# ScalarE's copy of unit 2's second product put ahead of GELU and the down matrix, and one pair of x tiles loaded by GpSimd's queue

## The chip, the cores and the metric

The kernel runs on one core of one Trainium2 chip. The metric is device time in microseconds of one execution. The kernel before has a median of 968.74 us over three runs (968.30 to 969.22).

## What is computed

A conditioned mixing step, then a feed-forward block with 4-bit weights, and a residual. `x` is 32 x 64 x 512, so 2048 tokens of width 512; the inner width is 4096; every matrix is stored as 4-bit codes in int32 words with one float scale per block of 32.

```python
w = cond_weights[conditions]                    # 32 samples, 64x64 each
h = einsum('bct,bcd->bdt', x, w)                # hidden state, 2048 tokens x 512
gate = h @ dequant(gate_W).T                    # 512 -> 4096
up   = h @ dequant(up_W).T
inter = gelu_tanh(gate) * up
out = x + inter @ dequant(down_W).T             # 4096 -> 512
```

## The kernel before, in words

**Tiles.** `acc` holds all of x as 16 tiles of 128 tokens (two samples each) and takes the output sums in place. `load_x(engine, k)` (line 294) loads the pair of tiles 2k and 2k+1, 512 KB, and counts on `x_loaded[k]`. The 64x64 matrices of the samples lie in `mix`: for tiles 4 to 7 they are loaded directly by SyncE (samples 8 and 10) and ScalarE (9 and 11 to 15) with `load_mix`, for the others by 12 indirect loads on GpSimd's queue (`gather`, line 371).

**Start.** TensorE multiplies x by the matrices in the order of `H_ORDER` (line 79): tiles 4 and 5 (need `x_loaded[2]`), 0 and 1 (`x_loaded[0]`, gathered matrices), then a transposition of the scales' maxima (`turn_max`, line 1158), 6 and 7 (`x_loaded[3]`), 2 and 3, and after them the tiles of the second half. SyncE issues in the order of lines 339 to 354: the pair 2, the matrices of samples 8 and 10 (after a wait for the clamped sample numbers), the pair 0, three loads of scales, the pairs 3 and 1, then the packed weights. GpSimd makes two index patterns (lines 365 to 369), then waits for `row_made` and gathers.

**Units.** The inner width goes in 16 blocks of 256, the tokens in two halves; unit u is block u // 2 and half u % 2. From unit 2 on TensorE forms each unit's gate and up by a seven-product scheme: `UNIT_ORDER` (line 59) interleaves products (GATE, n), (UP, n) with the eight down tiles k of the unit before. Each entry of `UNIT_ORDER` is six matmuls of 128x512. Every operand is split into a high and a low half-precision part, hence three matmuls a term (lines 1081 to 1083).

**Who waits for whom in unit 2.** Products 1, 6 and 7 share one pair of PSUM banks. ScalarE copies them to `part` with `keep_product(u, n)` (line 556), and TensorE may begin product 6, 7 and 4 only when the copy of 1, 6 and 7 is done (line 1098). VectorE's `sum_of` (line 843) adds other banks to the copies; `gelu` (line 562) runs on ScalarE; `inter` (line 850, VectorE) multiplies by up; `inter_hi` (line 575, ScalarE) and `inter_lo` (line 862, VectorE) split the result; `add_down` (line 868, VectorE) adds a down tile into `acc`. There are two PSUM banks for down tiles, so down tile k may start only when `add_down` of tile k-2 is done (line 1144). The weights of the next block are prepared beside this: `turn` on VectorE, `down_hi(i, c)` (line 544) on ScalarE (two operations, the high part and a scaled copy), then `down_lo(i, c)` (line 430) on GpSimd. Unit 2 also prepares the last operands of the second token half: `difference_of(1, T1..T4)` on VectorE (line 815), `hidden_hi(1, ...)` on ScalarE and `hidden_lo(1, ...)` on GpSimd.

The order on each engine is written out by hand: ScalarE's for unit 2 in lines 651 to 693, VectorE's in lines 978 to 1042 (there: add_down 1, turn, `inter(2, C11)`, `difference_of(1, T3)`, `mask`, `scale_units`, add_down 2, `inter_lo(2, C11)`, `difference_of(1, T4)`, shift, add_down 3, `sum_of(2, C22)`, turn, add_down 4, `inter(2, C22)`, turn, `inter_lo(2, C22)`, `inter(2, C21)`, add_down 5), GpSimd's in lines 480 to 492 (`down_lo(1, 0)`, `down_lo(1, 1)` end the list of unit 1; then `scale(2, GATE, 0)` and `scale(2, GATE, 1)`, four `hidden_lo`).

Of the kernel before, what the change touches and what calls it, by code (L numbers as in the profile page):

```python
# [82 lines left out]
def build(nc, x, itok, cond_w, gate_q, gate_s, up_q, up_s, down_q, down_s, out):  # L83
# [14 lines left out]
    with ctx:  # L98
# [159 lines left out]
        def quad(u, q):  # L258
            return QUADS * u + (QUAD if u >= 2 else FIRST_QUAD)[q] + 1
# [6 lines left out]
        def half(i, kind, stage):  # L266
            return 2 * kind + stage if i == 0 else 6 + 8 * (i - 1) + 3 * kind + stage
# [4 lines left out]
        def piece(i, kind, c):  # L272
            return 6 * i + 2 * kind + c

        def col(i, kind, c):
            return w_col[:, piece(i, kind, c) % 4, :]
# [17 lines left out]
        def load_x(engine, k):  # L294
            tiles = slice(k * 2, k * 2 + 2)
            engine.dma_start(acc[:, tiles, :], x_tok[tiles].rearrange("t p h -> p t h")).then_inc(x_loaded[k], 16)

        def load_packed(engine, i, kind):
            words, scale = ((gate_q, gate_s), (up_q, up_s), (down_q, down_s))[kind]
            run = 2 if kind == DOWN else KC  # L300
            for g in range(G):
                to = slice(g * R, (g + 1) * R)
                if kind == DOWN:
                    w_from = words[:, i * (2 * G * HP) + g * 2 * HP:i * (2 * G * HP) + (g + 1) * 2 * HP]
                    s_from = scale[:, i * (2 * G) + g * 2:i * (2 * G) + (g + 1) * 2]
                else:
                    w_from = words[i * 2 * P:(i + 1) * 2 * P, g * KC * HP:(g + 1) * KC * HP]
                    s_from = scale[i * 2 * P:(i + 1) * 2 * P, g * KC:(g + 1) * KC]
                engine.dma_start(packed[to, kind, :].rearrange("r (b w) -> r b w", w=run * HP),
                                 w_from.rearrange("(b r) w -> r b w", r=R)).then_inc(packed_loaded[kind], 16)  # L310
                engine.dma_start(scales[to, kind, :].rearrange("r (b k) -> r b k", k=run),
                                 s_from.rearrange("(b r) k -> r b k", r=R)).then_inc(packed_loaded[kind], 16)

        def load_mix(sequencer, engine, b):
            tile, side = b // 2, b % 2
            sample = sequencer.value_load(held_first[0:1, b:b + 1], min_val=0, max_val=SAMPLES - 1)
            engine.dma_start(mix[side * C:(side + 1) * C, tile, :],
                             cond_w[bass.ds(sample, 1)].rearrange("o c d -> (o c) d")
                             ).then_inc(mix_loaded[tile - 4], 16)
# [3 lines left out]
        @block.sync  # L323
        def _(sp):
            sp.dma_start(who_first[:, :], itok.rearrange("(o b) -> o b", o=1)).then_inc(who_first_loaded, 16)

            def load(i, kind):

                if i:
                    sp.wait_ge(shift_done, 6 * (i - 1) + 2 * kind + 2)  # L330
                    sp.wait_ge(scale_done, 3 * (i - 1) + kind + 1)
                load_packed(nc.sync, i, kind)

            def load_scales(kind):
                sp.dma_start(all_scales[:, kind, 0:SCALES],
                             (gate_s, up_s, down_s)[kind].rearrange("(p n) k -> p (n k)", p=P)
                             ).then_inc(scales_loaded[kind], 16)

            load_x(nc.sync, 2)
            sp.wait_ge(who_first_held, 1)  # L340
            for b in (8, 10):
                load_mix(sp, nc.sync, b)
            load_x(nc.sync, 0)
            load_scales(GATE)
            load_scales(UP)
            load_scales(DOWN)
            load_x(nc.sync, 3)
            load_x(nc.sync, 1)
            load_packed(nc.sync, 0, GATE)
            load_x(nc.sync, 4)  # L350
            load_packed(nc.sync, 0, UP)
            for k in (5, 6, 7):
                load_x(nc.sync, k)
            load_packed(nc.sync, 0, DOWN)
            for i in range(1, PAIRS):
                for kind in (GATE, UP, DOWN):
                    load(i, kind)
            for t in range(TT):
                sp.wait_ge(acc_done, TILES * (UNITS - 2) + t + 1)
                sp.dma_start(out_tok[t], acc[:, t, :]).then_inc(stored, 16)  # L360
            sp.wait_ge(stored, 16 * TT)

        @block.gpsimd
        def _(pool):
# [2 lines left out]
                               channel_multiplier=1).then_inc(chan_made, 1)  # L367
            pool.wait_ge(chan_made, 2)
            nc.gpsimd.iota(behind[:, :], [[1, P]], base=0, channel_multiplier=-1).then_inc(behind_made, 1)

            def gather(t, gathered):
                pool.indirect_dma_start(
                    out=mix[:, t, :], out_offset=None,
                    in_=cond_w.rearrange("s c d -> (s c) d"),
                    in_offset=bass.IndirectOffsetOnAxis(ap=row[:, t:t + 1], axis=0)
                ).then_inc(gathered, 16)
# [125 lines left out]
        def _(act):  # L502
# [41 lines left out]
            def down_hi(i, c):  # L544
                act.wait_ge(w_col_done, piece(i, DOWN, c) + 1)
                if i >= 2:
                    act.wait_ge(tile_done, TILES * 2 * (i - 1))
                to = (slice(None), i % 2, 0, slice(None), slice(c * 256, (c + 1) * 256))
                nc.scalar.activation(  # L549
                    w_down[to].rearrange("p k (b r) -> p k b r", r=R),  # L550
                    col(i, DOWN, c).rearrange("p (b k r) -> p k b r", k=2, r=R), ACT.Copy).then_inc(w_hi_done, 1)
                act.wait_ge(w_hi_done, half(i, DOWN, c + 1))
                nc.scalar.activation(w_down[:, i % 2, 2, :, c * 256:(c + 1) * 256], w_down[to], ACT.Copy,
                                     scale=1.0 / LO_UP).then_inc(w_small_done, 1)

            def keep_product(u, n):
                act.wait_ge(product_done, product(u, UP, n))

                act.wait_ge(inter_lo_done, quad(u - 1, {1: C11, 6: C12, 7: C22}[n]))
                nc.scalar.activation(part[:, :, KEPT_AT[n], :], both_banks(n), ACT.Copy).then_inc(kept_done, 1)  # L560
# [14 lines left out]
            def inter_hi(u, q):  # L575
                act.wait_ge(inter_done, quad(u, q))
                if u >= 2:

                    act.wait_ge(tile_done, TILES * (u - 1))
                source = first[:, :] if q == C21 else part[:, GATE, QUAD_AT[q], :]  # L580
                nc.scalar.activation(split[:, 0, u % 2, q, :], source, ACT.Copy,  # L581
                                     scale=1.0 / LO_UP).then_inc(inter_hi_done, 1)
# [68 lines left out]
            for u in range(2, UNITS):  # L651
                i = u // 2 + 1
                more = i < PAIRS
                even = u % 2 == 0
                keep_product(u, 1)
                if u == 2:
                    down_hi(1, 0)
                gelu(u, C11)
                if u == 2:
                    down_hi(1, 1)  # L660
                if u == 3:
                    weights_hi(i, GATE, 3)
                if more and not even:
                    weights_hi(i, UP, 1)
                keep_product(u, 6)
                inter_hi(u, C11)
                if more and not even:
                    weights_hi(i, UP, 2)
                keep_product(u, 7)
                if u == 2:  # L670
                    hidden_hi(1, T1)
                    hidden_hi(1, T2)
                if more and even:
                    weights_hi(i, GATE, 1)
                elif more:
                    weights_hi(i, UP, 3)
                gelu(u, C22)
                if u == 2:
                    hidden_hi(1, T3)
                    hidden_hi(1, T4)  # L680
                inter_hi(u, C22)
                gelu(u, C21)
                if more and even:
                    weights_hi(i, GATE, 2)
                elif more:
                    down_hi(i, 0)
                inter_hi(u, C21)
                gelu(u, C12)
                if more and even and u > 2:
                    weights_hi(i, GATE, 3)  # L690
                elif more and not even:
                    down_hi(i, 1)
                inter_hi(u, C12)
# [528 lines left out]
```

## Time and profile before

| what | us |
|---|---|
| median of three runs | 968.74 (968.30 to 969.22) |
| the profiled execution's own time | 968.65 |
| its span in the trace | 966.9 |
| TensorE busy (PE) | 954.9 |
| VectorE busy (DVE) | 740.6 |
| GpSimd busy (POOL) | 419.0 |
| ScalarE busy (ACT) | 376.0 |

The span is the time from the first to the last traced instruction; 1.75 us lie around it. PE is TensorE's matmul stream and PEld its weight loads, which run beside it; SPq, ACTq and POOLq are the issuing queues. Matmuls overlap: a row says 0.38 us for one, but the starts are 0.216 us apart. Busy shares are averages over the whole span; what a change in one place is worth is read from the waits there.

### The profile page before, as it was taken

The page shows a single profiled execution, that of the slowest core. Times are in us where ns is not written, and L with a number is a line of the kernel's source. Part 1 is how long each engine was busy: PE and PEld are TensorE (multiplying, and loading weights), DVE is VectorE, ACT ScalarE, POOL GpSimd, SP SyncE. Part 2 cuts the span into 40 slices and gives each one's busy share as a digit, 9 for nine tenths or more (in the row PEclk, how much of TensorE's full clock was granted, in tenths as well). Part 3 has the DMA queues.
Part 4 walks back from the last instruction along what each step waited for, and adds up shares of the span by engine and source line. Part 5 has one row for each costly group of instructions (what it writes and reads, how often), then busy time and mean ns, then how long its engine had stood idle before and what let it go on. Part 6 is the DMA issues. An engine that isn't in the chain of part 4 may idle for free.

```text
span 966.9 us, 12596 instructions
## 1 busy us (share of the span) xinstructions
PE 954.9 (99%) x4518; PEld 445.9 (46%) x4518; DVE 740.6 (77%) x950; ACT 376.0 (39%) x542; POOL 419.0 (43%) x369
## 2 busy tenths in 40 slices
PE   7999899999999999999999999999999999999998
PEld 7744344444444444444444444444444444444443
DVE  4979987777868778686877868687776868778546
ACT  2572443343334334343433333444333343433321
POOL 5468683452616344261534527144351724536000
PEclk9999999999999999999999999999999999999999
DMA  7501101110100111011011101101110010100013
GB/s 197 103 12 17 20 13 18 18 12 12 24 12 13 16 21 13 12 21 15 13 12 23 14 12 17 20 13 12 17 19 12 13 24 13 12 1 0 1 44 131
DMA packets 143216, 23.90 MB, mean 25 GB/s; under 512 B 138482, under 2 KB 138482, under 8 KB 143154
## 3 DMA queue, kind: packets, MB, share of 16 engines
q1 hardware_dynamic: 142290, 22.60, 13.3%
q8 instruction: 36, 0.59, 0.2%
q0 software_dynamic: 384, 0.39, 0.2%
q14 instruction: 26, 0.21, 0.1%
q10 hardware_dynamic: 480, 0.10, 0.1%
HBM read 18.87 MB, written 4.19 MB: 24 GB/s over the span
## 4 chain that ended last, share of the span: by engine, by line
PE 92%; DVE 2%; ACT 2%; issue 2%; DMA 1%; SPq 0%; DVEq 0%; ACTq 0%
PE bank L1081 30%; PE bank L1082 30%; PE bank L1083 30%; PE bank L1065 2%; DMA acc<-x 1%; DVE acc L871 1%; DVE shifted L727 0%; ACT hidden L519 0%; ACT split L581 0%; DVE w_col L772 0%; ACT hidden L522 0%; ACT hidden L512 0%; DVE part L860 0%; ACT part L560 0%; DVE h_full L835 0%
## 5 line engine op out<-in xcount | busy, mean ns | idle before, releaser
L1081 PE MATMUL bank<-hidden,w_hi 128*128 128x512 f16 x888 | 337.6, 380 | 2.8 <-ACT part L560 2.5
L1082 PE MATMUL bank<-hidden,w_hi 128*128 128x512 f16 x888 | 337.5, 380 | 0.0
L1083 PE MATMUL bank<-hidden,w_lo 128*128 128x512 f16 x888 | 337.3, 380 | 0.0
L871 DVE SCALAR_TENSOR_TENSOR acc<-bank,down_unit,acc 128x512 f32<-128x512 f32 x256 | 189.6, 741 | 83.6 <-PE bank L1083 82.3
L1081 PE MATMUL bank<-w_down,split 128*128 128x512 f16 x512 | 194.0, 379 | 0.0
L1082 PE MATMUL bank<-w_down,split 128*128 128x512 f16 x512 | 194.0, 379 | 0.0
L1083 PE MATMUL bank<-w_down,split 128*128 128x512 f16 x512 | 194.0, 379 | 0.0
L572 ACT ACTIVATE part<-part,gate_unit 128x512 f32<-128x512 f32 x90 | 64.7, 719 | 240.7 <-DVE part L848 240.7
L1081 PEld LDWEIGHTS bank<-hidden,w_hi 128*128 128x128 f16 x888 | 87.0, 98 | 114.6 <-ACT part L560 12.0
L1083 PEld LDWEIGHTS bank<-hidden,w_lo 128*128 128x128 f16 x888 | 87.1, 98 | 105.4 <-issue 1.1
L848 DVE TENSOR_TENSOR part<-bank,part 128x1024 f32<-128x1024 f32 x90 | 109.1, 1213 | 34.2 <-PE bank L1083 32.8
L1082 PEld LDWEIGHTS bank<-hidden,w_hi 128*128 128x128 f16 x888 | 87.1, 98 | 101.0 <-issue 0.8
L384 POOL TENSOR_TENSOR w_row<-codes,scale_now 128x512 f32<-128x512 f16 x92 | 97.7, 1081 | 80.6 <-DVE scale_now L746 80.6
L560 ACT ACTIVATE part<-bank 128x1024 f32<-128x1024 f32 x90 | 91.6, 1018 | 104.1 <-PE bank L1083 104.1
L400 POOL TENSOR_TENSOR w_sum<-w_col 128x256 f32<-128x256 f32 x30 | 28.1, 937 | 204.5 <-DVE w_col L772 204.3
L865 DVE SCALAR_TENSOR_TENSOR split<-split,part 128x512 f16<-128x512 f16 x96 | 88.9, 926 | 35.0 <-ACT split L581 34.5
L772 DVE STREAM_TRANSPOSE w_col<-w_row 128x512 f32<-128x512 f32 x96 | 92.8, 969 | 12.1 <-POOL w_row L384 11.9
L432 POOL TENSOR_TENSOR w_down<-w_col,w_down 128x512 f16<-128x512 f32 x32 | 36.9, 1154 | 135.9 <-ACT w_down L549 135.9
L424 POOL TENSOR_TENSOR w_lo<-w_sum,w_hi 128x1024 f16<-128x1024 f32 x30 | 72.0, 2400 | 33.9 <-ACT w_hi L529 33.8
L860 DVE SCALAR_TENSOR_TENSOR part<-part,inter_unit 128x512 f32<-128x512 f32 x90 | 74.7, 829 | 15.0 <-ACT part L572 9.5
L1081 PEld LDWEIGHTS bank<-w_down,split 128*128 128x128 f16 x512 | 50.1, 98 | 60.7 <-issue 0.3
L1083 PEld LDWEIGHTS bank<-w_down,split 128*128 128x128 f16 x512 | 50.1, 98 | 60.4
(98 smaller groups left out, 808.9 us busy)
## 6 DMA issues: line engine op xcount, KB each, us to landing
acc<-x SPq DMA_DIRECT2D x8, 512.0 KB, 5.0
packed<-L_ffn_gate_W_packed SPq DMA_DIRECT2D x64, 64.0 KB
packed<-L_ffn_up_W_packed SPq DMA_DIRECT2D x64, 64.0 KB, 2.0
packed<-L_ffn_down_W_packed SPq DMA_DIRECT2D x64, 64.0 KB, 2.3
out<-acc SPq DMA_DIRECT2D x16, 256.0 KB, 2.0
scales<-L_ffn_gate_scales SPq DMA_DIRECT2D x64, 4.0 KB
scales<-L_ffn_up_scales SPq DMA_DIRECT2D x64, 4.0 KB, 2.0
scales<-L_ffn_down_scales SPq DMA_DIRECT2D x64, 4.0 KB, 2.2
```

Source lines behind the costliest of these rows:

```text
L384: nc.gpsimd.tensor_tensor(w_row[:, c, :].rearrange("p (b i t) -> p t b i", t=2, i=HP), codes[:, :, c * 256:(c + 1) * 256].bitcast(F16).rea ...
L424: nc.gpsimd.tensor_tensor(lo[:, S1:S4 + 1], w_sum[:, :], hi[:, S1:S4 + 1], ALU.subtract).then_inc(w_lo_done, 1)
L560: nc.scalar.activation(part[:, :, KEPT_AT[n], :], both_banks(n), ACT.Copy).then_inc(kept_done, 1)
L572: nc.scalar.activation(part[:, GATE, QUAD_AT[q], :], part[:, GATE, QUAD_AT[q], :], ACT.Gelu_apprx_tanh, scale=unit).then_inc(gelu_done, 1)
L772: nc.vector.transpose(to, source).then_inc(w_col_done, 1)
L848: nc.vector.tensor_tensor(whole, both_banks(n), whole, ALU.add).then_inc(sum_done, 1)
L860: nc.vector.scalar_tensor_tensor(gate, gate, unit, up, ALU.mult, ALU.mult).then_inc(inter_done, 1)
L865: nc.vector.scalar_tensor_tensor(split[:, 1, u % 2, q, :], split[:, 0, u % 2, q, :], -LO_UP, source, ALU.mult, ALU.add).then_inc(inter_lo_ ...
L871: nc.vector.scalar_tensor_tensor(tile, down_bank(k), down_unit[:, u % 2:u % 2 + 1], tile, ALU.mult, ALU.add).then_inc(acc_done, 1)
L1081: nc.tensor.matmul(ps, a_hi, b_hi, start=(opens and n == 0), stop=False, skip_group_check=True)
L1082: nc.tensor.matmul(ps, a_hi, b_lo, start=False, stop=False, skip_group_check=True)
L1083: made = nc.tensor.matmul(ps, a_lo, b_hi_for_lo, start=False, stop=(n == len(terms) - 1), skip_group_check=True)
```

## The change

Two independent edits. SyncE no longer issues the pair 0 of x; GpSimd does, after its index patterns and ahead of its gathers. And in unit 2 alone ScalarE's list changes from (copy 1, down_hi 0, GELU of C11, down_hi 1, copy 6, inter_hi of C11, copy 7) to (copy 1, copy 6, GELU of C11, down_hi 0, inter_hi of C11, down_hi 1, copy 7). The order of the later units is as before (`more and not even` and `u > 2` leave it alone).

```diff
@@ block.sync
             for b in (8, 10):
                 load_mix(sp, nc.sync, b)
-            load_x(nc.sync, 0)
             load_scales(GATE)
@@ block.gpsimd
             nc.gpsimd.iota(behind[:, :], [[1, P]], base=0, channel_multiplier=-1).then_inc(behind_made, 1)
+            load_x(nc.gpsimd, 0)
@@ block.scalar, for u in range(2, UNITS)
                 keep_product(u, 1)
                 if u == 2:
-                    down_hi(1, 0)
+                    keep_product(u, 6)
                 gelu(u, C11)
                 if u == 2:
-                    down_hi(1, 1)
+                    down_hi(1, 0)
                 if u == 3:
                     weights_hi(i, GATE, 3)
                 if more and not even:
                     weights_hi(i, UP, 1)
-                keep_product(u, 6)
+                if u > 2:
+                    keep_product(u, 6)
                 inter_hi(u, C11)
+                if u == 2:
+                    down_hi(1, 1)
                 if more and not even:
                     weights_hi(i, UP, 2)
                 keep_product(u, 7)
```

## Rows read from the trace of the kernel before

**Rows 1.** The page's first part: busy time, share of the span, instructions.

```profile
PE 954.9 (99%) x4518; PEld 445.9 (46%) x4518; DVE 740.6 (77%) x950; ACT 376.0 (39%) x542; POOL 419.0 (43%) x369
```

**Rows 2.** The waits of PE over the whole span: total us, times, longest.

```profile
PE bank L1065 <- DMA split<-L_cond_weights: 2.6, 1, 2.6
PE bank L1081 <- ACT part L560: 2.5, 1, 2.5
...
PE bank L1065 <- DMA acc<-x: 0.5, 1, 0.5
PE bank L1051 <- DVE w_max L877: 0.4, 1, 0.4
```

**Rows 3.** The timeline of the start: start us, us, engine, line, operation, idle before.

```profile
1.17 0.42 SPq L296 DMA_DIRECT2D acc<-x  x1
...
3.77 1.12 POOL L372 DMA_INDIRECT split<-L_cond_weights,row  x1 [2.27 <-DVE row L707]
5.04 0.80 SPq L296 DMA_DIRECT2D acc<-x  x1
...
5.57 7.95 PE L1065 MATMUL bank<-split,acc 64*128 64x64 f32 x64 [2.58 <-DMA split<-L_cond_weights]
13.95 0.59 PE L1051 MATMUL bank<-identity,w_max 128*3 128x128 f32 x2 [0.42 <-DVE w_max L877]
...
15.04 2.13 PE L1065 MATMUL bank<-split,acc 64*128 64x64 f32 x16 [0.50 <-DMA acc<-x]
```

**Rows 4.** DMA: two slices (share and GB/s last), then issues with us to landing.

```profile
4.00:5.00 1.00, 0.00 (x0) 0.00 (x0) 0.00 (x0) 0.00 (x0) 0.89 (x1) 1.00 0.24 64
...
7.00:8.00 1.00, 1.00 (x13) 1.00 (x12) 0.00 (x0) 0.00 (x0) 0.69 (x2) 1.00 0.82 317
...
split<-L_cond_weights SPq DMA_DIRECT2D x2, 16.0 KB, 2.3
...
acc<-x SPq DMA_DIRECT2D x1, 512.0 KB, 7.6
```

**Rows 5.** The chain of work that ended last: one early 512-column matmul.

```profile
37.06 0.43 PE bank L1083
```

**Rows 6.** PE's timeline in unit 2.

```profile
105.88 0.38 PE L1083 MATMUL bank<-hidden,w_lo 128*128 128x512 f16 x1
...
107.17 0.38 PE L1083 MATMUL bank<-w_down,split 128*128 128x512 f16 x1
110.05 0.39 PE L1081 MATMUL bank<-hidden,w_hi 128*128 128x512 f16 x1 [2.50 <-ACT part L560]
...
125.60 0.38 PE L1081 MATMUL bank<-w_down,split 128*128 128x512 f16 x1
```

**Rows 7.** ACT's timeline in unit 2.

```profile
106.61 0.71 ACT L572 ACTIVATE part<-part,gate_unit 128x512 f32<-128x512 f32 x1
107.79 0.63 ACT L549 ACTIVATE w_down<-w_col 128x512 f16<-128x512 f32 x1 [0.48 <-DVE w_col L772]
...
108.99 1.01 ACT L560 ACTIVATE part<-bank 128x1024 f32<-128x1024 f32 x1
```

**Rows 8.** DVE's timeline in unit 2.

```profile
108.65 2.17 DVE L832 SCALAR_TENSOR_TENSOR h_full<-hidden,h_negative,h_full 128x1024 f32<-128x1024 f32 x1
110.74 0.68 DVE L735 TENSOR_SCALAR codes<-shifted 128x1024 uint16<-128x1024 uint16 x1
...
116.73 1.22 DVE L848 TENSOR_TENSOR part<-bank,part 128x1024 f32<-128x1024 f32 x1 [0.43 <-PE bank L1083]
...
124.54 0.74 DVE L871 SCALAR_TENSOR_TENSOR acc<-bank,down_unit,acc 128x512 f32<-128x512 f32 x1
```

**Rows 9.** POOL's timeline in unit 2.

```profile
106.11 1.16 POOL L432 TENSOR_TENSOR w_down<-w_col,w_down 128x512 f16<-128x512 f32 x1 [4.04 <-ACT w_down L549]
108.50 1.24 POOL L432 TENSOR_TENSOR w_down<-w_col,w_down 128x512 f16<-128x512 f32 x1 [1.22 <-ACT w_down L549]
...
116.47 4.23 POOL L443 TENSOR_TENSOR hidden<-h_full,hidden 128x1024 f16<-128x1024 f32 x2 [2.25 <-ACT hidden L519]
```

## The prediction

> **What bounds the kernel now.** First the page's busy shares: TensorE works 954.9 us of a 966.9 us span [rows 1], so only the 12 us in which it stands, and the rate of its matmuls, can be won. Next, the waits of TensorE: the first matrices (2.6 us), one wait for ScalarE's copy L560 (2.5), the x tiles (0.5) and the maxima of the scales (0.4) [rows 2]. Then the timelines around these. At the start TensorE multiplies four tiles from 5.57 on for 7.95 us, to 13.52, then stands, transposes maxima at 13.95, and stands again for the x pair 3 until 15.04 [rows 3]. In unit 2 the last matmul of down tile 2 starts at 107.17 and product 7 could start 0.22 later, at 107.39; it starts at 110.05 [rows 6], because the copy of product 6 runs from 108.99 to 110.00 [rows 7]. Its data were there at 106.26 [rows 6]; ScalarE was busy or waiting with GELU and the two down pieces [rows 7]. No stall after this one is large enough to matter. The rows also show who else is tight: VectorE is 77% busy over the span [rows 1], and in unit 2 it decides below.
>
> **Edit 1, the x pair 0.** *SyncE's queue.* It loses one issue of 0.80 us at 5.04 [rows 3]; everything behind it (three loads of scales, x pairs 3 and 1, packed weights) is issued 0.80 earlier. Pair 0 also leaves the transfers ahead of them: between 4 and 5 us the DMA engines are 24% busy, between 7 and 8 they are 82% busy at 317 GB/s [rows 4], so 512 KB cost about 524/386 = 1.4 us of a full queue. Pair 3, landed at 15.0 after 7.6 us [rows 3, 4], should land about 12.8; by the issue time alone, 14.2. The maxima come earlier too.
>
> *GpSimd's queue.* It takes one more issue, ahead of 12 gathers. Before the first gather it stands for 2.27 us [rows 3]. The nearest rows for the issue are 0.42 and 0.80 on SyncE's queue and 1.12 for a gather of 128 rows [rows 3]; pair 0 has 256 runs of 2 KB, so the ends are 0.4 and 2.24 us. I take 1.1, nearest to the gather, as it is the same queue. All of these fit in the idle time, so I cost it at nothing. Were it 1 us longer, the gathers would land 1 us later; the first is needed after the 4 us of tiles 4 and 5, at about 9.5, so that also costs nothing until it is several us long.
>
> *TensorE.* With pair 3 and the maxima there, the sequence is 5.57 + 7.95 + 0.59 = 14.11 instead of 15.04 [rows 3]: 0.93 us gained. Against it: pair 0 now moves while pair 2 (issued at 1.17 [rows 3]) and the first matrices move, and it is those that TensorE waits 2.6 us for [rows 2]. A matrix load takes 2.3 us to land in idle DMA and sits in the queue behind pair 2 [rows 4]. The delay is between 0 (the engines are 24% busy at 4 us) and 1.4 us (all of pair 0 ahead). I take 0.4, nearer to nothing, since the transfer of a GpSimd DMA begins when pair 2 is mostly through. **Edit 1: -0.5 us, ends -0.9 and +0.5.**
>
> The Trainium skill speaks against more than this ("DMA: Bandwidth & Descriptors", Issuing engines are not separate DMA queues): a DMA started from another engine runs on the same 16 engines and saves only the issuer's time. By that rule alone pair 3 would come at 14.2 and the edit would bring 0.8 less the delay, 0.4; the sum hardly moves.
>
> *Clock.* The half-precision products begin at 36 us, and the first 11 matmuls are 0.43 us apart [rows 5], the spacing of the 1.2 GHz level; later ones are 0.216 apart [rows 6], 2.4 GHz. Those 11 cost 2.4 us over the higher level. Where the rise falls against an earlier start is not to be read here; I take no change, ends -1 and +1 us.
>
> **Edit 2, ScalarE's order in unit 2.** *The stall.* Copy 6 can start at 106.30 and takes 1.01 [rows 6, 7], ends at 107.31, before 107.39. The 2.66 us stall is gone. What is late next?
>
> *ScalarE's others.* GELU starts at 107.22 instead of 106.61, ends about 107.93 [rows 7]; VectorE's inter came at 107.99, so no loss. down_hi(1, 0) moves to 107.83 from 105.41. inter_hi follows at 109.03 and down_hi(1, 1) at 109.55 instead of 107.79 [rows 7]. Copy 7 follows at 110.75 and is needed only at 115.2 (four entries of 1.295 us after 110.0).
>
> *GpSimd.* Its passes of down_lo ran at 106.11 and 108.50 [rows 9], each 0.70 after ScalarE's piece. They move to 108.53 and 110.25.
>
> *VectorE.* It decides the sum. Row L832 took 2.17 us from 108.65 [rows 8], exactly to 1.08 after GpSimd's pass ended at 109.74 [rows 9]. So I read it as an operation of 1.1 us that waited until the pass was through, 1.09 us. The first pass, at 106.11, met nothing: VectorE then did PSUM reads and a transposition, which are not delayed in this trace. After the change the first pass (108.53) takes exactly the place of the second, so L832 again ends at 110.82. The second pass arrives at 110.25, while L832 runs, and goes next, for 1.16 us from about 110.7; the mask that was to start at 110.74 [rows 8] waits until about 111.85. Less the 0.1 by which VectorE's operations overlap, VectorE is 0.98 late. Up to 116 nothing absorbs it. At 116.73 VectorE had waited 0.43 for TensorE [rows 8]; that slack is used up, but ScalarE's hidden_hi and GpSimd's two passes from 116.47 to 120.70 [rows 9] also start 0.98 later, and inter(2, C22) waits for their end. Ends: 0.47 and 0.98 late; I take 0.85, nearer to the latter because of those passes.
>
> *TensorE meets VectorE.* Down tile 7 needs add_down 5, which ended at 124.54 + 0.74 = 125.28 [rows 8]; the tile started at 125.60 [rows 6]. The slack was 0.32. Without the stall TensorE would come at 122.94 and stand until add_down 5 is done at 125.28 + 0.85 + 0.04 = 126.17: **0.57 us later than before.** The stall has moved to this place and grown. Later down tiles and copies are shifted by no more than this.
>
> The rule beside it is the Trainium skill's ("SBUF — State Buffer", Who interferes with whom): a VectorE instruction with two SBUF inputs, or in a 2-port mode, and a GpSimd instruction that reads SBUF block each other for the whole instruction, and whoever issues first goes first. By that rule, the trace agrees (2.17 us against 1.1). Without it the sum for edit 2 would be: VectorE 0.5 early from 116.73 on, tile 7 at 124.8, -0.8 us instead of +0.6.
>
> **Sum.** -0.5 (edit 1) + 0.6 (edit 2) + 0 (clock) = +0.1 on the profiled execution's 968.65 us, which is 0.09 below the median of 968.74. I forecast **968.7 us**. A measurement of this kernel can tell 0.2%, 1.9 us, from no change.
>
> **The rivals.**
> *A: no collision.* The mask gets ahead of the pass, or the passes are done in the gap. Then VectorE gains the 0.43 to 0.5 us that it waited at 116.73, tile 7 starts at 124.8, -0.8 us; with -0.5 to -0.9 of the start: 967.0 to 967.4. For it: the passes moved by other amounts than I reckon, since GELU or the inter before them is late. Against: the second pass arrives half a microsecond before the mask. With a clock that rises earlier it passes the 0.2% line. Chance 0.22.
> *B: the whole stall is won.* VectorE catches up before tile 7, by passes that fall elsewhere. -2.66 - 0.93 = -3.6: 965.1. Against: VectorE's rows at 108.65 and 110.74 have no idle time ahead of them [rows 8], and its add_down 5 is only 0.32 us ahead. Chance 0.12.
> *C: slower.* The place is VectorE between 110 and 125. If the delay does not stay one part of a pass but both of GpSimd's passes (1.16 and 1.24 [rows 9]) land on VectorE's path, add_down 5 is 2.4 late, tile 7 2.1 late; with a start that gains nothing because pair 0 delays the first matrices: 970.7. It decides against the kernel once add_down 5 ends after 126.2 in old time. For it: the one delay that the trace shows here, 1.09 us, is a whole pass, and more of VectorE's operations in this stretch read two SBUF operands. Against: it takes two more meetings than the old order has. Chance 0.12.
> The forecast keeps 0.54.
>
> **Numbers.** Forecast and A's larger part lie within 0.2%; B and about half of A, with the clock's +-1, are faster; C is slower. The forecast's own range is 967.4 to 969.8. The range of 8 in 10 reaches into A and most of C: 966.2 to 970.4.
>
> **What would show it.** In the start: the x pair 0 on GpSimd's queue near 1.5 us, its first gather still near 3.8; TensorE's first tile at 5.6 to 6.4; no gap between its four tiles and tile 6, at 14.1 to 14.5. In unit 2: no wait for L560 at product 7; a new wait of TensorE for VectorE's L871, near 2 to 3 us, before down tile 7; GpSimd's second w_down pass and a VectorE mask of over 1 us side by side; add_down 5 later, counted from product 1 of unit 2. I am wrong if TensorE passes down tile 7 without that wait (then B), if the mask is short (then A), or if the first tile starts after 7.

## The result, and the profile after

| | before | after |
|---|---|---|
| median of 12 runs, us | 968.60 | 970.83 |
| lowest and highest | 966.80, 969.29 | 968.34, 971.61 |
| the profiled execution | 968.65 | 968.68 |

The ratio is 1.0023, 95% interval 1.0015 to 1.0030: 2.2 us slower, just beyond the 0.2% line. I had forecast 968.7, no change, with a range up to 970.4. The profiled execution of the changed kernel is one of the two quickest of its twelve, so its trace shows the two edits, and a second trace (below) shows what the other ten have besides.

First the page's busy shares, to be read against [rows 1], then TensorE's waits against [rows 2].

```profile
PE 953.3 (99%) x4518; PEld 445.4 (46%) x4518; DVE 741.9 (77%) x950; ACT 375.8 (39%) x542; POOL 421.6 (44%) x370
```

```profile
PE bank L1068 <- DMA split<-L_cond_weights: 4.3, 1, 4.3
PE bank L1084 <- DVE acc L874: 3.0, 1, 3.0
...
PE bank L1084 <- POOL w_lo L411: 0.5, 1, 0.5
```

The waits for x and for the maxima are gone, and so is the one for ScalarE's copy. In their place the first matrices come later, and there is a new wait of 3.0 us for VectorE's `add_down` (now L874). Line numbers of VectorE and TensorE are 3 higher than before.

**The start**, against [rows 3]: the timeline, then two slices of the windows (DMA share and GB/s last), against [rows 4].

```profile
1.46 0.92 POOL L296 DMA_DIRECT2D acc<-x  x1
...
3.90 0.99 POOL L372 DMA_INDIRECT split<-L_cond_weights,row  x1 [1.52 <-DVE row L710]
...
7.40 7.73 PE L1068 MATMUL bank<-split,acc 64*128 64x64 f32 x64 [4.28 <-DMA split<-L_cond_weights]
...
15.06 0.59 PE L1054 MATMUL bank<-identity,w_max 128*3 128x128 f32 x2
...
15.57 2.13 PE L1068 MATMUL bank<-split,acc 64*128 64x64 f32 x16
```

```profile
4.00:5.00 1.00, 0.00 (x0) 0.00 (x0) 0.03 (x1) 0.00 (x0) 0.90 (x1) 1.00 0.93 313
5.00:6.00 1.00, 0.00 (x0) 0.00 (x0) 0.00 (x0) 0.00 (x0) 0.80 (x1) 1.00 0.70 232
```

The slice ahead of these, in the kernel before:

```profile
3.00:4.00 1.00, 0.00 (x0) 0.00 (x0) 0.64 (x5) 0.00 (x0) 0.23 (x1) 1.00 0.96 360
```

GpSimd's issue took 0.92 us inside its idle time and the first gather moved by 0.13: as costed. Before the change the DMA engines were 96% busy from 3 to 4 us and 24% from 4 to 5: pair 2 was through at about 4. Now they were 93% busy from 4 to 5. In the packed trace the packets of pair 0 start between 3.8 and 6.2 us, and the matrices' first ones at 5.1 instead of 4.5. So TensorE's first tile came at 7.40 instead of 5.57. After it there is no gap, but tile 6 comes at 15.57 against 15.04: 0.53 us late.

**Unit 2**, against [rows 6 to 9]: ScalarE, VectorE, GpSimd and TensorE.

```profile
105.73 1.02 ACT L560 ACTIVATE part<-bank 128x1024 f32<-128x1024 f32 x1 [3.88 <-PE bank L1086]
106.66 0.71 ACT L572 ACTIVATE part<-part,gate_unit 128x512 f32<-128x512 f32 x1
```

```profile
108.08 2.17 DVE L835 SCALAR_TENSOR_TENSOR h_full<-hidden,h_negative,h_full 128x1024 f32<-128x1024 f32 x1
110.18 1.64 DVE L738 TENSOR_SCALAR codes<-shifted 128x1024 uint16<-128x1024 uint16 x1
...
116.63 1.21 DVE L851 TENSOR_TENSOR part<-bank,part 128x1024 f32<-128x1024 f32 x1
...
124.78 0.74 DVE L874 SCALAR_TENSOR_TENSOR acc<-bank,down_unit,acc 128x512 f32<-128x512 f32 x1
```

```profile
107.96 1.21 POOL L432 TENSOR_TENSOR w_down<-w_col,w_down 128x512 f16<-128x512 f32 x1 [6.45 <-ACT w_down L549]
109.67 1.61 POOL L432 TENSOR_TENSOR w_down<-w_col,w_down 128x512 f16<-128x512 f32 x1 [0.49 <-ACT w_down L549]
```

```profile
125.58 0.39 PE L1084 MATMUL bank<-w_down,split 128*128 128x512 f16 x1 [3.04 <-DVE acc L874]
```

The engines entered this stretch 0.57 us earlier than before: VectorE's row L832 of before started at 108.65, it is now at 108.08. By down tile 7 the two kernels are level, 125.58 against 125.60. So edit 2 cost 0.55 us here. The mask beside GpSimd's second pass took 1.64 us instead of 0.68. The total of this stretch, 0.55 against the forecast 0.57, is right almost to the digit.

This execution was early by 0.57 in spite of the late tile 6, because in this execution its clock rose sooner. The chain of work shows the spacing fall from 0.43 to 0.22 at 38.8 us; before it was 40.8.

```profile
38.02 0.43 PE bank L1084
38.45 0.33 PE bank L1085
38.78 0.22 PE bank L1086
```

Five matmuls 0.43 us apart in place of 11 are worth 6 x 0.21 = 1.3 us. With that, +0.5 (start), +0.55 (unit 2) and -1.1 in all (the rise, less 0.2 us at a GpSimd wait near 96) give the zero of this one execution. The twelve executions together say +2.2, so something is in the others that this trace doesn't hold.

### The profile page after: what moved, and what is told of

Read it like the earlier page. It is cut to its first block, busy times and chain, and to the rows that moved or that the text cites. A ratio compares the mean times of both kernels' runs of the same rounds, so it can differ in the third digit from the quotient of the medians.

```text
span 966.9 us, 12596 instructions
## 1 busy us (share of the span) xinstructions
PE 953.3 (99%) x4518; PEld 445.4 (46%) x4518; DVE 741.9 (77%) x950; ACT 375.8 (39%) x542; POOL 421.6 (44%) x370
## 4 chain that ended last, share of the span: by engine, by line
PE 91%; DVE 4%; ACT 2%; issue 2%; DMA 1%; SPq 0%; DVEq 0%; ACTq 0%
PE bank L1084 29%; PE bank L1085 29%; PE bank L1086 29%; PE bank L1068 3%; DVE acc L874 1%; DVE shifted L730 1%; DVE w_col L775 0%; ACT split L581 0%; ACT hidden L519 0%; DVE split L868 0%; DMA split<-L_cond_weights 0%; DVE h_full L838 0%; DVE h_full L835 0%; DVE part L863 0%; DVE part L851 0%
## 5 line engine op out<-in xcount | busy, mean ns | idle before, releaser
L874 DVE SCALAR_TENSOR_TENSOR acc<-bank,down_unit,acc 128x512 f32<-128x512 f32 x256 | 189.7, 741 | 83.9 <-PE bank L1086 82.5
```

The lines of the kernel that those rows point to most:

```text
L874: nc.vector.scalar_tensor_tensor(tile, down_bank(k), down_unit[:, u % 2:u % 2 + 1], tile, ALU.mult, ALU.add).then_inc(acc_done, 1)
```

## The experiments

All times are medians of 11 executions (12 for down0_again), and the kernel before ran on the same chip beside each group of four: 968.35 for the first four, 968.26 for adds, adds_copy3, down0_first and x_later, 968.40 for the last four. Each group had another chip. Each execution also gives its mean granted clock, and the share of executions at 0.998 or less turned out to be what to look at: 3.4 us at half the clock, the fall shown below, take 0.0018 off a mean over 967 us. This mean leaves out the start. The profile's clock reads 1.00 from 36 to 40 us too, where the matmuls are 0.43 us apart, and how many of them are differs from trace to trace, from 5 to 11, so up to 1.3 us can differ unseen.

**both_again** is the changed kernel unaltered.

> The changed kernel once more, for the granted clock of many executions. In its first profiled execution TensorE stood 3.0 us before down tile 7 of unit 2, and the span was 966.9 us at a clock of 1.000; ten of its twelve executions had a clock of 0.996 to 0.998 and a span of 968.3 to 969.8. Theory 1 (the clock falls after this longer stall): most executions again near 971 us with a clock under 0.999, and a trace of such an execution shows 512-column matmuls 0.43 us apart behind down tile 7. Theory 2 (the start): such a trace shows the lower level only in the first 50 us, with more than 11 matmuls at 0.43 us.

970.36 us, ratio 1.0016 (1.0007 to 1.0025). Eight of 11 executions had 0.998 or less, and this time the profiled one did. TensorE's timeline behind the new wait, and the windows there (granted clock third from the end):

```profile
122.63 0.38 PE L1086 MATMUL bank<-w_down,split 128*128 128x512 f16 x1
126.05 0.61 PE L1084 MATMUL bank<-w_down,split 128*128 128x512 f16 x1 [3.04 <-DVE acc L874]
126.45 0.64 PE L1085 MATMUL bank<-w_down,split 128*128 128x512 f16 x1
126.88 0.64 PE L1086 MATMUL bank<-w_down,split 128*128 128x512 f16 x1
...
129.41 0.38 PE L1086 MATMUL bank<-hidden,w_lo 128*128 128x512 f16 x1
```

```profile
124.00:126.00 2.00, 0.00 (x0) 0.00 (x0) 1.99 (x3) 0.63 (x1) 2.00 (x2) 0.99 0.00 0
126.00:128.00 2.00, 1.95 (x5) 0.74 (x6) 1.97 (x3) 0.00 (x0) 2.00 (x3) 0.50 0.00 0
128.00:130.00 2.00, 2.00 (x7) 0.75 (x6) 2.00 (x4) 0.72 (x1) 1.92 (x3) 0.65 0.00 0
```

TensorE stood from 122.85 to 126.05. Then its granted clock was 0.50, the 1.2 GHz level, and eight matmuls ran 0.43 us apart until 129.4: 8 x 0.21 = 1.7 us that no trace of the kernel before has. From 126.05 to TensorE's last matmul it is 839.3 us; in the trace without the fall, from 125.58, it is 837.7. So 1.6 us of the fall reach the end. Theory 1 stands, for this execution; theory 2 falls for it, since the number of early matmuls at 0.43 is 11, as in the trace of before. They are six more than in the other trace of the changed kernel, which is 1.3 us of the 2.0 by which the spans of these two differ.

**x_only** is edit 1 alone.

```diff
-            load_x(nc.sync, 0)            # block.sync
+            load_x(nc.gpsimd, 0)          # block.gpsimd, after the second iota
```

> Only the x pair 0 moves to GpSimd's queue; ScalarE's order is the old one. The stall before product 7 stays at 2.7 us. The first matrices should land 1.8 us later (TensorE starts at 7.4) and tile 6 at 15.6 instead of 15.0: +0.5 us in the mean. Theory 1: the stall is as before, so the clock stays as in the kernel before and the time is 969.1. Theory 2 (start and clock): most executions near 970.5 with a clock of 0.998 or less.

968.86 us, ratio 1.0005 (0.9996 to 1.0014). The first tile started at 6.76, tile 6 at 14.94: level with before (15.04). The clock was at 0.998 in 4 of 11. Edit 1 alone is not distinguishable from nothing.

**order_only** is edit 2 alone (the change's diff in ScalarE's block, x loads as before).

> Only ScalarE's order in unit 2 changes. The stall moves to down tile 7, 3.0 us long, and TensorE is there 0.55 us later than before. Theory 1 (the clock falls behind the longer stall): 0.55 plus 1.7 us in most executions, so about 970.5, with a clock of 0.996 to 0.998. Theory 2 (the start makes the low clock): 969.2 with the clock of the kernel before. Had the reordering brought what its removed stall is worth, 966.0.

969.97 us, ratio 1.0013 (1.0004 to 1.0022), with the wait before down tile 7 the longest of TensorE's:

```profile
PE bank L1084 <- DVE acc L874: 3.0, 1, 3.0
PE bank L1068 <- DMA split<-L_cond_weights: 2.6, 1, 2.6
```

Seven of 11 executions had 0.998, mean 970.37; the other four had 1.000, mean 968.20. Edit 2 carries most of the loss. At a clock of 1.000 its four executions are level with the kernel before; whether that is a fair comparison is taken up at the end.

**before_again** is the kernel before.

> The kernel before, for the granted clock of many executions. Its times ran from 966.8 to 969.3. Theory 1: the clock is 0.999 or 1.000 in nearly all of them, and its spread comes from where the early rise falls (11 matmuls at the lower level in the one trace). Theory 2 says nothing else of it. If instead its clock is also 0.996 to 0.998 in many, the low clock is no property of the change and both theories fall.

968.60 us; 0.998 in 4 of 11. Over all 112 executions of the kernel before for which the clock was recorded it is 24, mean 969.10, against 968.23 for the rest. So the low clock is not the change's alone, as I had expected it to be: the kernel before has it in a fifth of its executions, and these are 0.9 us longer. That the fall lies behind the old wait of 2.66 us is likely, but both traces of the kernel before are of executions without it. The changed kernel (with both_again, 23) had it in 18, mean 970.88, against 968.43 for its other five. Four of the 18 had 0.996, twice what one fall takes off, and average 971.6; no trace shows one of them. The part of theory 1 that said "0.999 or 1.000 in nearly all of before" falls; its core stands.

**adds** takes the new wait away: on order_only, three `add_down` come one place earlier in VectorE's unit 2.

```diff
                 add_down(u - 1, 4)
+                if u == 2:
+                    add_down(1, 5)
                 inter(u, C22)
...
-                add_down(u - 1, 5)
+                add_down(u - 1, 6 if u == 2 else 5)
...
-                add_down(u - 1, 6)
+                add_down(u - 1, 7 if u == 2 else 6)
...
-                add_down(u - 1, 7)
+                if u > 2:
+                    add_down(u - 1, 7)
```

> The reordered ScalarE list of unit 2 on the old x loads, and in VectorE's list of unit 2 add_down 5, 6 and 7 one place earlier each, 5 now ahead of inter(2, C22). Theory (the low clock and the lost gain both hang on the 3.0 us wait before down tile 7): no wait of over 1.5 us for L871's work there, a granted clock of 1.000 or 0.999 in nearly all executions, TensorE bound next by the copies of unit 3, and 0.5 to 1.5 us less than the kernel before: 967.3. Rival (the low clock comes from the start, or from something else in the new order): clock 0.998 in six of ten as with the order alone, and 969 or more.

968.36 us, ratio 1.0003 (0.9994 to 1.0012), and a clock of 1.000 in all 11. The clock came back with the wait gone, as the theory had it. The chip was another than order_only's, but down0_first ran beside adds on the same chip and had 0.998 in 8 of 11. The time is a microsecond above what I expected: the waits of the rows below, before down tile 0 and products 6 and 7 of unit 3, sum to 2.7 us, so the work that was late is met one unit on.

```profile
126.72 0.38 PE L1087 MATMUL bank<-w_down,split 128*128 128x512 f16 x1 [0.60 <-DVE split L868]
132.40 0.39 PE L1087 MATMUL bank<-hidden,w_hi 128*128 128x512 f16 x1 [0.33 <-ACT part L560]
138.20 0.39 PE L1087 MATMUL bank<-hidden,w_hi 128*128 128x512 f16 x1 [1.75 <-ACT part L560]
```

**adds_copy3** also moves ScalarE's copy 6 in unit 3.

```diff
                 if u == 3:
+                    keep_product(u, 6)
                     weights_hi(i, GATE, 3)
...
-                if u > 2:
+                if u > 3:
                     keep_product(u, 6)
```

> As adds, and in unit 3 too ScalarE copies product 6 before it makes the weights of the next block. If the copies of unit 3 are what is late next, this passes more of the 2.66 us on: 965.9 to 966.5, against 967.3 of adds. If VectorE's sums are, it equals adds.

967.33 us, ratio 0.9988 (0.9979 to 0.9997), 1.0 under adds. The wait of 1.75 before product 7 of unit 3 is 0.29. I had expected another microsecond.

```profile
136.81 0.39 PE L1088 MATMUL bank<-hidden,w_hi 128*128 128x512 f16 x1 [0.29 <-ACT part L560]
```

**down0_first** and **down0_again** are one kernel: the old order, with copy 6 put between down_hi 0 and GELU.

```diff
                 if u == 2:
                     down_hi(1, 0)
+                    keep_product(u, 6)
                 gelu(u, C11)
                 if u == 2:
                     down_hi(1, 1)
...
-                keep_product(u, 6)
+                if u > 2:
+                    keep_product(u, 6)
```

> ScalarE's list of unit 2 is copy 1, down_hi 0, copy 6, GELU, down_hi 1, inter_hi, copy 7. GpSimd's first pass stays at 106.1, so only one pass meets VectorE's L832 and its mask runs free (0.7 us, not 1.6). Theory (the second pass on VectorE's path made it 1 us late): the copy of product 6 ends at 107.6, product 7 waits 0.2 us, VectorE is up to 0.3 us late at most, down tile 7 still waits about 2.2 us for add_down 5, and TensorE passes it 0.5 us earlier than in the kernel before. The wait is shorter than 3.0, so the clock falls in fewer executions: 967.9. Rival (the passes don't matter): same as the order alone, 970.0.

> The kernel down0_first once more, for a trace of an execution with a clock of 0.998 (eight of eleven had it, though its wait before down tile 7 is only 2.2 us). If the fall comes behind that wait: 8 matmuls 0.43 us apart after 125.2. If it comes elsewhere, the wait of 2.2 us isn't its cause. Time again near 969.6.

```profile
108.65 2.18 DVE L834 SCALAR_TENSOR_TENSOR h_full<-hidden,h_negative,h_full 128x1024 f32<-128x1024 f32 x1
110.75 0.68 DVE L737 TENSOR_SCALAR codes<-shifted 128x1024 uint16<-128x1024 uint16 x1
```

```profile
125.18 0.39 PE L1083 MATMUL bank<-w_down,split 128*128 128x512 f16 x1 [2.08 <-DVE acc L873]
```

These rows are of down0_first. The mask is back to 0.68, with GpSimd's first pass at 105.83: the collision of pass and mask is what that second pass made. The wait before tile 7 is 2.1 us, and TensorE passes the tile 0.4 us earlier than in the kernel before. At a clock of 1.000 the 11 executions of the two runs average 967.5, 0.7 under the kernel before. But 12 of 23 had 0.998 (8 of 11 and 4 of 12, mean 969.7), and the medians are 969.59 and 967.55, ratios 1.0008 (0.9999 to 1.0018) and 0.9998 (0.9989 to 1.0006). The second run was meant to catch a trace with the fall; its profiled execution had 1.000, so where the fall lies in this kernel wasn't seen. And a shorter wait fell more often than the old one of 2.66: length alone doesn't decide.

**x_later** is the old kernel with the pair 0 issued just ahead of the gathers.

```diff
             pool.wait_ge(row_made, 2)
+            load_x(nc.gpsimd, 0)          # and no load_x(nc.sync, 0)
```

> The old ScalarE order; x pair 0 is issued on GpSimd's queue after the wait for row_made, just ahead of the gathers, at 3.8 us instead of 1.5. Theory (its transfer ahead of the first matrices delayed TensorE's first tile by 0.9 to 1.8 us): the first tile starts at 5.6 to 6.0 again, tile 6 at 14.1 to 14.5 instead of 15.0: 967.7. If the gathers, 1.2 us later each, become the wait, a gap before tile 0 appears near 9.5 and the gain is gone: 968.5. If the matrices are late whatever the place of pair 0, it equals x_only, 968.9.

```profile
5.78 2.13 PE L1065 MATMUL bank<-split,acc 64*128 64x64 f32 x16 [2.59 <-DMA split<-L_cond_weights]
8.83 5.87 PE L1065 MATMUL bank<-split,acc 64*128 64x64 f32 x48 [0.92 <-DMA split<-L_cond_weights]
```

968.83 us, ratio 1.0004 (0.9995 to 1.0013). The first tile is early again at 5.78, as the theory said, but the second waits 0.92 for its matrices, which now are those that travel beside pair 0. Tile 6 starts at 15.14. The wait moves with the transfer, and nothing is gained. The time is that of x_only, but the way there is none of those that I named.

**late_copy** lengthens the old wait.

```diff
+                if u == 2:
+                    inter_hi(u, C11)
                 keep_product(u, 6)
-                inter_hi(u, C11)
+                if u > 2:
+                    inter_hi(u, C11)
```

> The kernel before, but in unit 2 ScalarE makes inter_hi of C11 ahead of the copy of product 6. The wait before product 7 grows from 2.66 to about 3.2 us, the length of the wait before down tile 7 in the changed kernel, at the old place. Theory A (the length of TensorE's wait decides how often the clock falls): 0.998 in six to eight of ten executions instead of a quarter, and 970.0. Theory B (the place or what follows decides): 0.998 in a quarter to four in ten as before, and 968.8 (0.5 us of longer wait).

```profile
108.65 0.39 PE L1084 MATMUL bank<-hidden,w_hi 128*128 128x512 f16 x1 [3.01 <-ACT part L560]
...
110.12 0.63 PE L1084 MATMUL bank<-hidden,w_hi 128*128 128x512 f16 x1
...
113.37 0.38 PE L1086 MATMUL bank<-w_down,split 128*128 128x512 f16 x1
```

969.48 us, ratio 1.0010 (1.0001 to 1.0018). Six of 11 executions had 0.998, and this trace shows the fall behind the wait of product 7: not at once, but from 110.12 on, 1.5 us after TensorE had started again, for about eight matmuls. At 55% it is between the two theories' numbers, and with 11 executions it settles neither. The executions with the fall average 969.67, the others 968.75: 0.9 us, as in the kernel before, where with the wait at down tile 7 it is 2.2 and more. The traces don't show such a difference between the places: from the end of the wait to TensorE's last matmul it is 854.9 us here and 853.2 in the kernel before, so the fall costs 1.7 us here and 1.6 at down tile 7.

**all_three** is adds_copy3 with down0_first's order of unit 2.

```diff
                 if u == 2:
+                    down_hi(1, 0)
                     keep_product(u, 6)
                 gelu(u, C11)
                 if u == 2:
-                    down_hi(1, 0)
+                    down_hi(1, 1)
...
                 inter_hi(u, C11)
-                if u == 2:
-                    down_hi(1, 1)
```

> adds_copy3 (early add_down 5 to 7, early copy 6 in unit 3) with ScalarE's unit 2 in the order copy 1, down_hi 0, copy 6, GELU, down_hi 1, inter_hi, copy 7, so that only one of GpSimd's passes meets VectorE. If VectorE's 1 us matters to what is left (waits of 0.75, 0.5 and 0.5 us before down tile 0, products 6 and 7 of unit 3), 0.5 to 1 us less than adds_copy3: 966.6, clock 1.000 in nearly all. If not, 967.4.

966.61 us, ratio 0.9983 (0.9975 to 0.9992), as expected: 1.8 us better than the kernel before beside it, 4.2 under the changed kernel's first median. No execution had 0.998. The largest waits past the start are small:

```profile
PE bank L1087 <- DVE acc L874: 0.5, 1, 0.5
...
PE bank L1087 <- POOL w_lo L411: 0.3, 1, 0.3
PE bank L1087 <- ACT part L560: 0.3, 1, 0.3
```

**adds_copy3_x** puts edit 1 on adds_copy3.

> adds_copy3 with the x pair 0 on GpSimd's queue as in the changed kernel: edit 1 where no low clock covers it. TensorE starts 1.2 to 1.8 us later and has no gap before tile 6, which comes at 14.9 to 15.6 instead of 13.9 to 15.5. Theory (the delay takes back the gain): the same as adds_copy3 within 0.4 us, 967.6. Had edit 1 brought the 0.5 us of the forecast: 966.8. If it costs what the late start costs: 968.5.

967.93 us, ratio 0.9995 (0.9987 to 1.0004), against 967.33 of adds_copy3, in another group of runs; the clock was 1.000 in all 11. Against the kernel before beside each, that is 0.5 us longer, which is within the intervals. Edit 1 brings nothing here and may cost some half a microsecond; the first tile is at 7.22 and tile 6 at 15.39.

```profile
7.22 7.73 PE L1072 MATMUL bank<-split,acc 64*128 64x64 f32 x64 [4.09 <-DMA split<-L_cond_weights]
...
15.39 0.97 PE L1072 MATMUL bank<-split,acc 64*128 64x64 f32 x6
```

How often the clock was at 0.998 or less, by the longest wait of TensorE past the start, on all chips together (a wait is counted here from 0.216 us after the start of the last matmul, so it is some 0.15 us longer than the profile's):

| wait, us | place | executions | at 0.998 or less | mean with, without, us |
|---|---|---|---|---|
| 3.2 | down tile 7 (after, both_again, order_only) | 34 | 25 | 970.7, 968.3 |
| 2.2 | down tile 7 (down0_first, down0_again) | 23 | 12 | 969.7, 967.5 |
| 3.2 | product 7 (late_copy) | 11 | 6 | 969.7, 968.8 |
| 2.7 | product 7 (before, x_only, x_later) | 134 | 33 | 969.2, 968.3 |
| 1.9 or less | adds, adds_copy3, adds_copy3_x, all_three | 44 | 0 | none, 967.7 |

The shares hold only roughly: the kernel before had 10 of 33, 4 of 33 and 6 of 35 on the three chips of the groups. x_only and x_later had 9 of 22, against its 24 of 112; whether the start adds to the falls behind product 7 is left open, but in adds_copy3_x, without the wait, it made none.

## Why the prediction was wrong, by its steps

- **The clock, "I take no change, ends -1 and +1 us": the step that failed.** I looked only for where the clock rises in the first 40 us. I did forecast a wait of "2 to 3 us" before down tile 7 (my own sum gives 126.17 - 122.94 = 3.2), and never asked what so long a stop does to the clock behind it. It falls in 25 of 34 executions with this wait, and in 24 of 112 of the kernel before. Over all executions with a recorded clock the changed kernel averages 970.35 and the kernel before 968.42, 1.9 us apart. A fall costs 1.6 to 1.7 us in the traces, so falls in 18 of 23 instead of 24 of 112 are (0.78 - 0.21) x 1.65 = 0.9 us. By the averages with and without it, 0.78 x 2.45 - 0.21 x 0.87, they would be 1.7. The first is the safer estimate, as the averages may hold something else besides the fall (below). It leaves 1.0 us for the two edits.
- **Edit 2, "0.57 us later than before": right.** 0.55 in the trace, with the mask at 1.64 us, the wait at tile 7 and its 3.0 us all in their places. The Trainium skill's rule ("SBUF — State Buffer", Who interferes with whom) made the sign: without the two engines blocking each other it would have been -0.8. The mask's 1.64 us against 0.68 agrees with it. At a clock of 1.000 order_only is level with the kernel before (968.20 against 968.23), 0.6 less than that. Its mean over all 11 executions agrees: 1.1 us above the kernel before beside it, where falls in 7 of 11 instead of 24 of 112 make 0.7 and the 0.55 comes on top.
- **Edit 1, "-0.5 us, ends -0.9 and +0.5": too hopeful; the delay of 0.4 us was too small.** The delay of the first tile was 1.2 us in one trace, 1.8 in another, beyond my end of 1.4. My reason, that pair 0 would begin to move when pair 2 was mostly through, was right: pair 2 was through at about 4 us and pair 0's first packets are at 3.8. What I missed is what it then stood ahead of: the matrices, issued at 3.3. I had taken their 2.3 us to landing for the time in idle DMA, but the engines were 96% busy from 3 to 4. The closed gap was worth more than I said: from the first tile to tile 6 it is 8.17 us instead of 9.47, 1.3 gained and not 0.93. So tile 6 came between 0.1 early and 0.5 late. Its size at tile 6 is no change, give or take; the old loads alone put tile 6 anywhere from 13.94 (adds) to 15.32 (before_again).
- **GpSimd's issue, "I take 1.1":** 0.92, hidden, as said.
- **Rival C** had the sign and, with 970.7, nearly the time, but not the mechanism: `add_down` 5 was not two passes late. The largest single part of the cost, the falls of the clock, sat on TensorE itself.
- At equal clocks of 1.000 the changed kernel's five executions average 968.43 and the kernel before 968.23. That this is the forecast's +0.1 is in part luck: edit 1's half microsecond did not come, and the executions that keep their clock are no random draw.

Not settled: why the fall is so frequent at down tile 7, where a wait of 2.2 us had it more often than the old wait of 2.7 at product 7. And why the averages with and without the fall differ by 2.2 to 2.5 us with the wait at tile 7 and by 0.9 with the wait at product 7, when the traces give 1.6 and 1.7. It is not that other waits hide a part of it: behind the stop no two matmuls start more than 0.43 us apart to the end, in any of the traces compared. The rest must lie ahead of the stop. The number of early matmuls at 0.43 us fits: it is 11 in the trace with the fall at tile 7 against 5, 6, 8 and 5 without (after, order_only, down0_first, down0_again), and 8 in the one with the fall at product 7 against 11, 11, 8 and 11 (before, before_again, x_only, x_later). That would add 1.1 us to the one difference and take 0.5 from the other. With one trace of a fall at each place this is an estimate, not shown.

## What to carry to other kernels

When a stall is removed, follow the freed engine to its next wait and note that one's length and place too: two stalls of equal length are not equal if TensorE's clock falls more often behind one of them. A single trace can miss such an effect; compare the granted clock over many executions. And don't compare only the executions that kept their clock: they can differ in something else. Here the gain of 1.8 us came only when the lists behind the new wait, VectorE's in unit 2 and ScalarE's in unit 3, were reordered along with the first.

## What the hardware showed that I had not expected

- After a stop of TensorE of 3.2 us the granted clock was 0.50 for eight matmuls, at once in the trace of both_again and 1.5 us after the restart in that of late_copy. By the mean clocks this comes in most executions and not in all (31 of 45), with the same instructions in the same order. Past the start, kernels with no stop over 1.9 us had it in none of 44 executions.
- The fall cost the same 1.6 to 1.7 us at both places, and all of it reached the end of the kernel.
- 512 KB issued from GpSimd's queue at 1.46 us delayed TensorE's first tile, which needs 16 KB loads issued at 3.3 us, by 1.2 to 1.8 us; issued at 4.0, it made the second tile wait for 0.9.
